# Two graph layers over a dense 8192 x 8192 adjacency: nine tiles moved from rows 13 to 15 into the last stage

**Profiler page.** The page is one execution under the profiler, slowest core; times in us unless marked ns, Lnnn a source line. Parts: engine busy times, 40 slices in busy tenths (PEclk is TensorE's granted clock), DMA queues, the critical chain, the costliest instruction groups (busy, mean ns, idle before and its releaser), DMA issues.

```text
span 1467.3 us, 16401 instructions
## 1 busy us (share of the span) xinstructions
PE 1456.3 (99%) x6519; PEld 1196.4 (82%) x6519; DVE 1022.5 (70%) x903; ACT 832.8 (57%) x604; POOL 275.7 (19%) x268
## 2 busy tenths in 40 slices
PE   9999999999999999999999999999999999999998
PEld 7888888888888888888888888888888888888776
DVE  6888778677675856657574575575575655759998
ACT  6666656556463645545453554554454445547897
POOL 0012102011020201002020020020020022133877
PEclk9999999999999999999999999999999999999999
DMA  9999899888787887889686797787788778989995
GB/s 369 383 371 372 331 340 339 313 316 314 301 304 280 308 294 262 317 268 322 235 291 245 245 326 271 252 310 261 266 290 273 255 266 343 391 274 393 353 355 205
DMA packets 70780, 447.77 MB, mean 305 GB/s; under 512 B 8576, under 2 KB 9728, under 8 KB 20528
## 3 DMA queue, kind: packets, MB, share of 16 engines
q1 hardware_dynamic: 59408, 415.72, 77.2%
q0 software_dynamic: 11024, 30.88, 6.9%
q10 hardware_dynamic: 272, 0.13, 0.0%
HBM read 427.82 MB, written 18.61 MB: 304 GB/s over the span
## 4 chain that ended last, share of the span: by engine, by line
PE 88%; DVE 6%; DMA 2%; issue 1%; ACT 1%; POOL 1%; SPq 0%; POOLq 0%; ACTq 0%; DVEq 0%
PE acc L788 31%; PE acc L794 16%; PE own L788 15%; PE late L788 11%; PE own L794 8%; PE late L794 5%; DVE a_lo L463 2%; DVE g_lo L463 2%; DMA raw<-tiles 2%; PE acc L802 1%; DVE stats L480 1%; ACT a_hi L292 1%; DMA out<-raw 1%; PE ps_tr L810 0%; POOL shift L714 0%
## 5 line engine op out<-in xcount | busy, mean ns | idle before, releaser
L463 DVE TENSOR_TENSOR a_lo<-raw,a_hi 128x2048 fp32r<-128x2048 f32 x358 | 818.7, 2289 | 419.3 <-ACT a_hi L292 417.9
L292 ACT ACTIVATE a_hi<-raw 128x2048 fp32r<-128x2048 f32 x358 | 686.2, 1918 | 556.1 <-PE own L788 316.1
L788 PE MATMUL acc<-a_hi,z_lo 128*128 128x512 f32 x1004 | 396.7, 395 | 1.2 <-ACT a_hi L292 1.2
L788 PE MATMUL acc<-a_hi,z_hi 128*128 128x512 f32 x1004 | 391.1, 390 | 0.0
L794 PE MATMUL acc<-a_lo,z_hi 128*128 128x512 f32 x1012 | 271.9, 390 | 0.6 <-DVE a_lo L474 0.2
L794 PEld LDWEIGHTS acc<-a_lo,z_hi 128*128 128x128 f32 x1012 | 189.1, 188 | 43.2 <-DVE a_lo L463 3.3
L788 PEld LDWEIGHTS acc<-a_hi,z_lo 128*128 128x128 f32 x1004 | 188.5, 188 | 41.8 <-issue 3.5
L788 PEld LDWEIGHTS acc<-a_hi,z_hi 128*128 128x128 f32 x1004 | 188.6, 188 | 40.2 <-issue 1.9
L788 PE MATMUL own<-a_hi,g_lo 128*128 128x512 f32 x492 | 191.6, 389 | 0.0
L788 PE MATMUL own<-a_hi,g_hi 128*128 128x512 f32 x492 | 191.4, 389 | 0.0
L788 PE MATMUL late<-a_hi,g_lo 128*128 128x512 f32 x332 | 132.2, 398 | 0.0
(11 more groups left out here) (185 smaller groups left out, 1044.7 us busy)
## 6 DMA issues: line engine op xcount, KB each, us to landing
raw<-tiles SPq DMA_DIRECT2D x392, 1024.0 KB, 6.3
low_spill<-raw POOLq DMA_DIRECT2D x24, 256.0 KB, 6.0
wide<-x_t POOLq DMA_DIRECT2D x16, 256.0 KB, 7.2
x_spill<-x POOLq DMA_DIRECT2D x16, 256.0 KB, 6.3
z_lo<-low_spill POOLq DMA_DIRECT2D x16, 256.0 KB, 8.6
low_spill<-low_own POOLq DMA_DIRECT2D x15, 256.0 KB, 5.8
z_hi<-x_spill POOLq DMA_DIRECT2D x15, 256.0 KB, 7.2
raw<-x_t SPq DMA_DIRECT2D x2, 512.0 KB, 4.2
```

Of the source, the lines that this page charges most:

```text
L292: nc.scalar.activation(a_hi_at[t], raw[:, n * TILE:(n + 1) * TILE].rearrange("p (c m) -> p c m", c=KC), ACT.Copy).then_inc(s_hi, 1)
L463: nc.vector.tensor_tensor(a_lo_at[t], raw[:, n * TILE:(n + 1) * TILE].rearrange("p (c m) -> p c m", c=KC), a_hi_at[t].bitcast(fp32), ALU.s ...
L788: done = nc.tensor.matmul(bank[:, :], part[:, c, :], a_hi_at[t][:, c, :], start=first and c == 0 and part is lo, stop=False)
```

**Timings so far.**

| | before |
|---|---|
| median of 3 runs | 1468.37 us |
| profiled execution: time, span | 1469.1 us, 1467.3 us |
| PE busy | 1456.3 us (99%) |
| DVE busy | 1022.5 us (70%) |
| ACT busy | 832.8 us (57%) |
| POOL busy | 275.7 us (19%) |
| DMA, mean | 305 GB/s |
| granted TensorE clock, mean | 0.999 |

**Computes.**

```python
def reference(x, adj, W0, b0, W1, b1):          # x 8192x128, adj 8192x8192, all float32
    l0 = x @ W0[:, :128].T + (adj @ x) @ W0[:, 128:].T + b0
    x = layernorm(x + l0)
    A = adj + eye(8192)
    D = A.sum(axis=1);  dinv = where(D > 0, D ** -0.5, 0)
    l1 = relu((dinv[:, None] * A * dinv[None, :]) @ (x @ W1.T + b1))
    return layernorm(x + l1)
```

**Patch.** Column 12 of the rows above (the tiles (i, 12) with i = 1, 2, 3, 5, 6, 7, 9, 10, 11) is no longer among the late tiles of rows 13, 14 and 15, and those rows have 9 late tiles fewer. The last stage starts at column 12 for every row block up to 12, where it started at column 13 for these nine, and has 58 tiles in place of 49. The count of all tiles stays 392, the number of late groups stays the same, and everything that is derived from the list of steps moves with it.

```diff
 def late_tiles(row):
     s, r = divmod(row, SB)
-    end = NB - SB + 1 if row > NB - SB else SB * s
-    return [[("L", SB * u + r, j) for j in range(max(SB * u + r, SB * (s - 1)), end)] for u in range(s)]
+    return [[("L", SB * u + r, j) for j in range(max(SB * u + r, SB * (s - 1)), SB * s)] for u in range(s)]
 ...
 def first_column(row):
-    return max(row, NB - SB + (row % SB > 0))
+    return max(row, NB - SB)
```

**Forecast.** The output waits for TensorE; 24.5 us saved in the rows is given back, more or less, by the last stage, where VectorE's slack returns about half of some 2.3 us: 1467.3 us, range 1465.2 to 1471.8.

**Effect.** About level: a run takes 0.19% more time than it did.

With the change the kernel takes 1470.73 us (median of 15 runs, 1467.35 to 1474.24); the kernel before, in 15 runs beside them, takes 1468.37 us (1466.58 to 1469.89). The ratio is 1.0019, 95% interval 1.0012 to 1.0025: slower by 0.19%. The spread has doubled, from 3.3 to 6.9 us. All lines of the kernel after stand four lines higher than those of before.

A forecast was written before the change was run, and what follows sets the result against it.

The forecast's parts named there:

- within 0.2%: Outcome class for the whole kernel's time against before: chance 0.55, beside 0.2 for faster and 0.25 for slower by over 0.2%.
- a limit of the transfers: Last stage: DMA queues may not sustain about 374 GB/s; at some 365 GB/s the time is about 1472 us.
- VectorE gets a little slack, about half of the 2.3 us comes back: Last stage: VectorE, full or nearly so, gets slack; of some 2.3 us lost to low-part waits about half returns.
- TensorE's sum for a block of four tiles: Last stage, per row block: 2.72 us for each tile plus 1.05 for the projection, 11.9 us with four tiles.
- 0.25 us for each: Weight loads waiting for low parts: about 0.25 us of each wait is hidden behind matmuls in flight.
- The sum: Last stage, per row block: VectorE 9.3 us against TensorE 9.2 with three tiles, 11.5 against 11.9 with four.
- The queues can't hold that rate: Last stage, strongest way to slower: some 365 GB/s over 58 tiles takes 178 us in place of 173, about 1472 us.

**Why the prediction was wrong.**

It forecast a small gain, 1467.3 us after 1468.37, and the kernel lost 2.4 us: 1470.73 us, slower by 0.19% (1.0019, 1.0012 to 1.0025). The time lies in the range of 1465.2 to 1471.8 and in the class "within 0.2%", which had 0.55, but by luck: the range reached so high for the sake of a limit of the transfers, which is not what cost the time.

**The main cause** is a GpSimd operation of 128 x 4 elements, the product of shift and rstd, on which ScalarE's last scaling of each row block waits. With four tiles to a block it takes 7.1 us in place of 1.5 in some blocks, from one to three of them in an execution; ScalarE waits 2.6 to 3.4 us for it, the next tile is rounded that much later, VectorE idles 2.4 us, TensorE 1.0 to 1.7 us, and the time grows by 2.1 to 2.5 us each time. With this one operation left out the kernel after fell to 1466.10 us (0.9985 of the kernel before, 0.9976 to 0.9994), and the kernel before stayed at 1468.41 (1.0004, 0.9995 to 1.0013). That edit shortens GpSimd's chain in every block; that it is the long ones that count is read from the traces.

**The times come in steps.** Three traces of the kernel with 58 tiles, the third with half of each tile loaded, have one, two and three such waits (2.6; 3.2 and 2.6; 3.4, 3.2 and 2.6 us); these executions took 1467.82, 1470.31 and 1472.40 us. That is 2.5 and 2.1 us a step, and going one step down from the first gives an estimate of about 1465.5. The lowest times measured with the work and the queues as they are were 1466.39 and, with half loads, 1465.62. One block, near 1434 us, had the long product in every trace of the kernel with 58 tiles in which the product was made and VectorE's work was whole; two others had it in one execution and not in the next. A fourth trace, with store and powers swapped in GpSimd's queue, has two such waits (3.2 and 2.6 us) and took 1472.85 us; there ScalarE also waited 3.4 us for a store. The wide spread was thus part of the finding, and one trace, of an execution of 1467.82 us, hid the loss.

**"VectorE gets a little slack, about half of the 2.3 us comes back"** was right in its direction. TensorE's sum for a block of four tiles, 11.9 us, was near: in the kernel after the projections of such blocks follow each other every 11.8 to 12.4 us (222 matmuls in 50 us are 0.225 us each and not 0.227, which moves nothing). Weight loads into the main banks waited for low parts 4 times (2.5 us) instead of 14 (5.2 us). With the product left out of both kernels, 58 tiles take 1466.10 us and 49 take 1468.41: 2.3 us in favour of the change, twice what was forecast. That this is the whole of the forecast's 2.3 us is chance: in these two traces all waits for low parts fell from 5.4 us (15) to 2.2 us (5), and less 0.25 us for each, as the forecast counted, that is 0.7 us. Where the rest comes from is open.

**What failed is the step behind it: that VectorE's slack or want of it reaches the time through the subtractions alone.** The sum took VectorE's and TensorE's work per block, 11.5 against 11.9 us, and put GpSimd, at 19% of the span, at nothing without giving a reason. But GpSimd's four small operations per block sit between VectorE's statistics and ScalarE's scaling, and VectorE's operations with two inputs from SBUF can hold them off: the product took 7.1 us, and left out it gave back what made the kernel slower. In the kernel before, the last of them took 4.87 us at the longest in the last stage, and ScalarE's scaling waited for it only 0.9 to 1.3 us from 1330 us on, up to the last tile's rounding; behind that a longer wait no longer delays a tile. Behind the 4.87 us it was the relu that waited, for the store that stood behind the product in GpSimd's queue, and TensorE hardly felt it (with the product left out that wait is gone and the time is the same):

```profile
1376.28 4.87 POOL L714 TENSOR_TENSOR shift<-shift,rstd 128x4 f32<-128x4 f32 x1
...
1389.64 1.14 ACT L343 ACTIVATE raw<-late,dinv 128x128 f32<-128x128 f32 x4 [2.70 <-DMA out<-raw]
...
1392.73 0.47 PE L788 MATMUL acc<-g_hi,g_lo 128*128 128x512 f32 x1 [0.23 <-ACT g_hi L292]
```

With four tiles the product begins in the first of two subtractions back to back, and if it doesn't get in between them, the next residual, the identity that is added to a diagonal tile and another subtraction hold it off too; every product of 7.1 us in the traces has this run of five beside it.

**Why a change of the row length does this** is read from the traces, not tested apart: with three tiles the row's sum (one input from PSUM) falls right ahead of the statistics of the row before, with four a tile apart, so that the product comes at another point of VectorE's sequence. What decides whether it slips in between two subtractions is open; both outcomes were seen from starts of 1402.80 and 1402.82 us, each about 0.85 us into the subtraction.

**"The queues can't hold that rate"**, named as the strongest way to slower, with about 1472 us, came near the time for a wrong reason. With half of each raw tile loaded in the last stage the kernel after stayed at 1470.22 us (1.0011, 1.0002 to 1.0020) and the kernel before at 1467.99 (0.9997). A share of 0.96 to 1.00 said that transfers were always under way, not that anything waited for them: ScalarE waited 6.8 us for tiles in the last stage of the execution that took 1467.82 us, 6.1 us of it before 1316 us, and TensorE was busy 40 of the 40 us from 1300 to 1340.

**Halving VectorE's subtractions** in the last stage took the kernel after to 1464.40 us (0.9973), with a spread of 0.8 us: it gives VectorE time and lets the product through, which then took at most 1.16 us. **Putting the scaling and the store one tile later** gave the kernel after 1467.75 us (0.9999): a product of 7.07 us then cost ScalarE 0.3 us, but a result buffer came free too late once (2.0 us); in the kernel before the same delay cost 6.4 us, by three waits of 3.0 to 3.9 us for stores. **With the order of the store and the powers swapped** in GpSimd's queue the kernel after took 1470.00 us (1.0017), with the long products still there and the wait of 3.4 us for a store added.

**What to carry to other kernels.**

When a stage leaves VectorE no gaps, look at what hangs on small GpSimd operations, and at which in-order queue waits for them: the busy shares of GpSimd say nothing about it, its longest single operation against its shortest does. Placing the wait later in the queue helps only while the buffers that it holds allow it (1467.75 us with 58 tiles, 1474.39 with 49). Leaving one such operation out gave more (1466.10 us), but it changes the result; a kernel that needs fewer of them and computes the same was not tried. If a change widens the spread of the times, trace several executions before explaining it, and count the waits in each.

**What the runs showed of the hardware.**

A GpSimd operation on 128 x 4 elements took 0.20 us beside an idle or one-input VectorE and 7.07 to 7.09 us through a run of VectorE operations with two SBUF inputs; the change from one such operation to the next let it in in one execution (1.49 us) and not in another (7.09 us). VectorE's subtraction of 128 x 2048 took 2.26 to 2.29 us throughout, whichever of the two happened. The transfers' share was about 0.6 with half loads (1470.22 us) and near 1 with full ones (1470.35 us).
